# One 128x16 transpose of the row maxima in place of four of 128x4

### What is the reference?

```python
def attn(x):                                     # x: 32 x 512 x 256, H=8, DH=R=32
    xh = x.reshape(b_, s_, H, DH)
    q, k, v = lowrank(xh, Uq, Vq, bq), lowrank(xh, Uk, Vk, bk), lowrank(xh, Uv, Vv, bv)
    scores = jnp.einsum('bqhd,bkhd->bhqk', q, k) / DH ** 0.5
    return jnp.einsum('bhqk,bkhd->bqhd', softmax(scores), v).reshape(b_, s_, D)

def ffn(x):                                      # HIDDEN = 768
    h = silu(x @ wg.T) * (x @ wu.T)
    return h @ wd.T

x = layernorm(x + attn(x))
x = layernorm(x + ffn(x))
```

### What was edited?

The tile of the maxima is laid out by head and then by query tile, so that its sixteen columns are transposed at once to 16 partitions of 128 columns, where before there were four transposes to 4 partitions, each filling 128 of 512 columns. The high and low parts are 16x128 in place of 4x512. The two DMAs are not edited: they read the new tiles in the same order of elements and write the same two rows of `g_stack`.

```diff
-        neg_hi = sb("neg_hi", [GH, SEQ], F32R)
-        neg_lo = sb("neg_lo", [GH, SEQ], F32R)
+        neg_hi = sb("neg_hi", [GH * T, P], F32R)
+        neg_lo = sb("neg_lo", [GH * T, P], F32R)
...
-        row_neg = sb("row_neg", [P, NG, T, GH])
+        row_neg = sb("row_neg", [P, NG, GH, T])
...
-                for t in range(T):
-                    last = nc.tensor.transpose(ps_m[0:GH, 0, t * P:(t + 1) * P], row_neg[:, g, t, :], ident[:])
-                last.then_inc(negt_ready, 1)
+                nc.tensor.transpose(ps_m[0:GH * T, 0, 0:P], row_neg[:, g, :, :].rearrange("p j t -> p (j t)"),
+                                    ident[:]).then_inc(negt_ready, 1)
...
-                    nc.scalar.copy(neg_hi[:], ps_m[0:GH, 0, :]).then_inc(neghi_done, 1)
+                    nc.scalar.copy(neg_hi[:], ps_m[0:GH * T, 0, 0:P]).then_inc(neghi_done, 1)
...
-                    v.tensor_reduce(row_neg[:, g, q, j:j + 1], ps_s[:, q % 2, :], AX.X, ALU.max,
+                    v.tensor_reduce(row_neg[:, g, j, q:q + 1], ps_s[:, q % 2, :], AX.X, ALU.max,
                                     negate=True).then_inc(max_done, 1)
...
-                    v.tensor_tensor(neg_lo[:], ps_m[0:GH, 0, :], neg_hi[:].bitcast(F32), ALU.subtract).then_inc(neglo_done, 1)
+                    v.tensor_tensor(neg_lo[:], ps_m[0:GH * T, 0, 0:P], neg_hi[:].bitcast(F32), ALU.subtract).then_inc(neglo_done, 1)
```

### What did one profiled run look like?

One profiled execution on the slowest core, in us unless ns is written; L12 is line 12 of the kernel. 1 busy time (PEld: TensorE's weight loads), 2 busy tenths in 40 slices (PEclk: granted clock), 3 DMA queues, 4 the chain that ended last, 5 costly groups with the idle time before them and its releaser, 6 DMA issues.

```text
span 1812.5 us, 33440 instructions
## 1 busy us (share of the span) xinstructions
PE 1700.6 (94%) x9704; PEld 1117.6 (62%) x9704; DVE 1274.2 (70%) x2422; ACT 1141.0 (63%) x2122; POOL 1395.0 (77%) x903
## 2 busy tenths in 40 slices
PE   5677999999999999999999999999999999999986
PEld 4343666666666666666666666666666666666654
DVE  4655777776777777677777767777776777777744
ACT  1345676666676666666666666666666676666653
POOL 0246888887898788789878878987887898688883
PEclk9789999999999999999999999999999999999999
DMA  4544455445445544544554454455445445445300
GB/s 107 94 93 93 94 118 91 100 100 108 104 100 112 98 98 95 108 106 99 111 96 100 96 107 105 97 114 95 101 96 108 104 99 112 88 98 105 71 25 24
DMA packets 114068, 175.20 MB, mean 97 GB/s; under 512 B 16704, under 2 KB 51136, under 8 KB 113856
## 3 DMA queue, kind: packets, MB, share of 16 engines
q1 hardware_dynamic: 113856, 172.62, 45.6%
HBM read 53.02 MB, written 16.78 MB: 39 GB/s over the span
## 4 chain that ended last, share of the span: by engine, by line
PE 84%; DMA 5%; issue 4%; DVE 3%; POOL 3%; ACT 2%; SPq 0%; ACTq 0%; POOLq 0%; DVEq 0%
PE ps_f L696 17%; PE ps_st L621 14%; PE ps_s L599 13%; PE ps_pv L636 13%; PE ps_f L710 10%; DMA g_stack<-c_rows 5%; PE ps_m L667 3%; PE ps_m L647 3%; PE ps_m L566 2%; PE ps_m L678 2%; PE ps_m L609 2%; PE ps_m L657 1%; POOL hid_lo L446 1%; PE ps_m L586 1%; PE ps_m L587 1%
## 5 line engine op out<-in xcount | busy, mean ns | idle before, releaser
L1003 DVE TENSOR_REDUCE row_neg<-ps_s 128x1 f32<-128x512 f32 x1024 | 687.5, 679 | 281.4 <-PE ps_s L599 274.8
L821 ACT ACTIVATE probs<-ps_st 128x512 f32<-128x512 f32 x1024 | 599.1, 597 | 281.1 <-PE ps_st L621 232.4
L416 POOL TENSOR_TENSOR tile_sum<-tile_sum,probs 128x1024 f32<-128x1024 f32 x256 | 607.1, 2388 | 8.6 <-ACT probs L821 8.6
L621 PE MATMUL ps_st<-g_stack,k_stack 100*128 100x512 f32 x1024 | 454.7, 445 | 24.3 <-issue 23.9
L599 PE MATMUL ps_s<-k_stack,g_stack 98*128 98x512 f32 x1024 | 421.1, 412 | 43.2 <-issue 17.3
L696 PE MATMUL ps_f<-x_t,gu_hi 128*128 128x512 f32 x1536 | 424.0, 399 | 6.3 <-DVE tanh_g L1050 3.7
L412 POOL TENSOR_TENSOR tile_sum<-probs 128x1024 f32<-128x1024 f32 x128 | 303.3, 2391 | 102.4 <-ACT probs L821 72.9
L696 PEld LDWEIGHTS ps_f<-x_t,gu_hi 128*128 128x128 f32 x1536 | 287.2, 189 | 79.0 <-DVE tanh_g L1050 6.6
L621 PEld LDWEIGHTS ps_st<-g_stack,k_stack 100*128 100x128 f32 x1024 | 196.5, 192 | 220.6 <-issue 134.2
L636 PE MATMUL ps_pv<-probs,x_v 128*32 128x512 f32 x2048 | 277.0, 613 | 0.0
L446 POOL TENSOR_TENSOR hid_lo<-hid,hid_hi 128x512 fp32r<-128x512 f32 x192 | 245.9, 1287 | 15.6 <-ACT hid_hi L862 15.1
(11 more groups left out here) (113 smaller groups left out, 1712.4 us busy)
## 6 DMA issues: line engine op xcount, KB each, us to landing
k_stack<-xt SPq DMA_DIRECT2D x256, 128.0 KB, 2.5
g_stack<-gt_hi SPq DMA_DIRECT2D x128, 256.0 KB
x_a<-in_L_attn_x SPq DMA_DIRECT2D x32, 512.0 KB, 5.8
k_stack<-xt SPq DMA_DIRECT2D x256, 64.0 KB, 2.1
g_stack<-gt_lo SPq DMA_DIRECT2D x64, 256.0 KB
x_v<-in_L_attn_x SPq DMA_DIRECT2D x64, 256.0 KB, 4.3
x_r<-in_L_attn_x SPq DMA_DIRECT2D x32, 512.0 KB, 5.1
out_x<-x SPq DMA_DIRECT2D x32, 512.0 KB, 2.6
```

What stands on the lines that cost most here:

```text
L416: nc.gpsimd.tensor_tensor(total, total, probs[:, here % RING, heads, :], ALU.add).then_inc(add_done, 1)
L621: mm(ps_st[:, j % 2, :], k_stack[0:ROWS, slot, k * P:(k + 1) * P], g_stack[0:ROWS, slot, :], start=True, stop=True).then_inc(st_ready, 1)
L821: nc.scalar.activation(probs[:, here % RING, j, :], ps_st[:, j % 2, :], ACT.Exp).then_inc(exp_done, 1)
L1003: v.tensor_reduce(row_neg[:, g, q, j:j + 1], ps_s[:, q % 2, :], AX.X, ALU.max, negate=True).then_inc(max_done, 1)
```

### How long did it take before?

| | before |
|---|---|
| median of three runs | 1816.13 us (1814.16 to 1819.2) |
| profiled execution, its own time | 1814.32 us |
| span of the profile | 1812.5 us |
| granted TensorE clock, mean | 0.98 |
| PE busy (TensorE matmul) | 1700.6 us (94%) |
| POOL busy (GpSimd) | 1395.0 us (77%) |
| DVE busy (VectorE) | 1274.2 us (70%) |
| ACT busy (ScalarE) | 1141.0 us (63%) |
| share of PE in the chain that ended last | 84% |

### Did it help?

About level: a run takes 0.4% less time than it did.

The kernel with the change takes 1809.64 us (median of 20 runs, 1804.65 to 1816.69), the kernel before 1817.45 us (median of 20 runs). The ratio is 0.996, with a 95% interval of 0.995 to 0.9971: faster by about 8 us, where 20 were forecast. The profiled execution took 1807.13 us, its span is 1805.3 us, 7.2 us under that of before.

The account below looks back on a forecast made before the run. The prediction took TensorE, 94% busy and holding 84% of the chain, as the bound. Its 21 us saving less about 1 us net gave 20 us, hence 1796 us, range 1782 to 1811 us.

Parts of the forecast that it names:

- one transpose of sixteen columns: At the transpose of the maxima: estimated to cost what one of four columns did, 0.11 us.
- delay by the sixteen short pieces: Transfers of the maxima: landing 0.698 us later in 64 groups costs 45 us, giving 1840 us; slower by over 0.3%: 0.07.
- the main term: TensorE's transposes of the maxima: three of four removed, 64 groups x 0.33 = 21 us of TensorE's time given back.
- the 23.9 us of nine unexplained waits: TensorE ahead of the second pass: looked like waiting for the maxima; shorter copy and subtraction could save 11 us at most.
- the rows around one transpose: Chain rows showing four transposes between score product and feed-forward products, no idle time around them, 0.44 us per group.
- the waits for transfers: TensorE's waits for the maxima rows and c_rows (15.4 us): could swallow part of the saving; about 1 us net off.

### Why was the prediction wrong in size?

**What the forecast had right.** It expected a faster kernel, and one transpose of sixteen columns does cost what one of 128x4 did, 0.11 us. TensorE's busy time fell by 16.5 us. No delay by the sixteen short pieces exists: with pieces of that kind alone the kernel before kept its time (ratio 0.9987).

**The step that failed** is the main term, 64 groups x 0.33 us = 21 us, all taken as lying on the path because TensorE was busy for 94% of the span with no idle time around the transposes. The measured gain is 8 us. With only the three transposes taken away, and copies and transfers as before, the ratio was 0.9969, so it is TensorE's saved time itself that does not come through. Over 27 cycles of the profiled pair (a cycle is the 51 us of two groups of heads, with two transposes) 17.8 us should have gone and 3.4 did: 8.5 us were lost behind GpSimd's chain of work, and 5.9 at the turns of TensorE's loop, where TensorE waits for its own code.

**Away from the loop's turns GpSimd holds it back.** The second half of the down projection (L710, in the block of every second transpose) needs GpSimd's last `hid_lo`, the low part of the hidden tile. GpSimd's work towards it starts when VectorE's moments (mean and variance of a layer norm) are there. In the traces of before and after, one cycle each (start us, us, engine, what, idle before and its releaser), GpSimd has

```profile
997.31 0.20 POOL L432 TENSOR_TENSOR var_eps<-mean_var,eps 128x4 f32<-128x4 f32 x1 [1.06 <-DVE mean_var L1038]
...
1007.25 1.27 POOL L446 TENSOR_TENSOR hid_lo<-hid,hid_hi 128x512 fp32r<-128x512 f32 x1
```

```profile
1149.74 0.20 POOL L433 TENSOR_TENSOR var_eps<-mean_var,eps 128x4 f32<-128x4 f32 x1 [0.84 <-DVE mean_var L1038]
...
1159.66 1.27 POOL L447 TENSOR_TENSOR hid_lo<-hid,hid_hi 128x512 fp32r<-128x512 f32 x1
```

and TensorE's weight load for that product waits for it in both kernels:

```profile
1008.57 0.19 PEld L710 LDWEIGHTS ps_f<-wd_hi,hid_hi 128*128 128x128 f32 x1 [0.29 <-POOL hid_lo L446]
```

```profile
1160.98 0.19 PEld L710 LDWEIGHTS ps_f<-wd_hi,hid_hi 128*128 128x128 f32 x1 [0.36 <-POOL hid_lo L447]
```

From the end of GpSimd's wait for VectorE's moments to the end of the last `hid_lo` it is 1008.52 - 997.31 = 11.21 us before and 1160.93 - 1149.74 = 11.19 after. The second transpose of each cycle stands inside these 11 us on TensorE's side (in the trace after, at 1156.47), so what it saves is waited off 4.5 us later. Over the 18 cycles away from the loop's turns, the parts are, in us (X is the transpose in the first half of the blocks; means from the traces):

| kernel | X to the end of the wait for the moments | GpSimd to the end of `hid_lo` | from there to the next X | cycle |
|---|---|---|---|---|
| before | 18.24 | 11.28 | 21.93 | 51.44 |
| after | 17.99 | 11.29 | 21.97 | 51.25 |
| after, code moved | 17.99 | 11.36 | 21.98 | 51.33 |
| after, less GpSimd work ahead of the wait | 17.91 | 11.32 | 21.98 | 51.21 |
| before, less GpSimd work ahead of the wait | 18.25 | 11.31 | 21.94 | 51.49 |

Only the first column moved, by 0.25 to 0.34 us: that is the first transpose of the cycle. The second one's 0.33 us are lost in each cycle. TensorE's weight load for the down projection began 0.05 us after the end of `hid_lo` in every one of these cycles. In 14 of the 18, before and after alike, GpSimd had no gap ahead of a `hid_lo` in this stretch, and it took 11.19 to 11.25 us. Before the change TensorE's products ran on without idle time at this place, so the two engines were level: an earlier TensorE only waits. A later one is waited for: with a dearer product in place of the transposes, 0.31 us more per group, GpSimd had such a gap in all 18 cycles, the stretch took 11.66 us, and the cycle 52.13. This is the main cause away from turns: 0.19 us of 0.66 came through, 8.5 us were lost over 18 cycles. It is read from the traces; a kernel with less GpSimd work inside the 11 us was not tried. Taking 1.1 us of GpSimd's work away ahead of its wait left the time where it was (1808.83 us, ratio 0.9954), as a fixed 11.3 us behind that wait would have it.

**The grown wait for transfers is where the time shows, not the cause.** Ahead of the first pass TensorE waited 16.6 us between 200 and 1690 us after the change, and 7.3 before. A likely reason, not shown, is that the shorter code had moved the fetches of TensorE's code onto other DMA issues of SyncE: 34 of the 72 issues that met a fetch after the change took 0.2 to 1.3 us longer than others of their kind. With the code moved by 168 waits that run once, this wait fell to 9.3 us, TensorE waited for `hid_lo` more often (2.1 us in 8 places in place of 1.3 in 3), and the cycle was no shorter: 51.33 us.

**At the turns of the loop nothing was gained at all.** The forecast took the 23.9 us of nine unexplained waits for waits on the maxima. All but the first are waits for TensorE's own code at the loop's eight turns: they recur about every 158 us, the trace has a fetch of code in each, and moving the code changed them, with no work changed. The eight took 21.8 us before and 25.2 after. In the three that took 3.66 to 4.09 us the trace has two fetches begun within 0.5 us of each other, and the granted clock was at 1.2 GHz for about 7 us behind them; in the other five, and in all eight before, one fetch, and they took 2.26 to 3.04 us. So a cycle with a turn went from 55.89 to 55.97 us where it should have lost 0.66, and 5.9 us of the saving were gone. That is one trace of each kernel, but the others agree: 56.30 to 57.35 us in the three more with one transpose per group and no code added ahead of the loop (all three long executions of their kernels), 55.20 to 55.83 in the four more with TensorE's old work. That the placement of the code can do this, and more, is shown by the kernel that only had its code moved: 1836.87 us (ratio 1.0094) against 0.996 for the change, with cycles of 58.50 us at the turns. The Trainium skill, in "Runtime: NRT & Kernel Launch", section "Instruction fetch mechanics", says that an engine's code comes in blocks of 16 KiB and that a taken branch to code outside the window waits for a fetch. The trace agrees: queue 8 carried 98 packets with 1.61 MB, about 16 KB each, and TensorE stood idle for 2.4 to 4.1 us at each of the eight turns.

**The uncertain rest.** The first 242 us, up to the 8th group, gave 3.9 us in the profiled pair, of which 7 x 0.33 = 2.3 can be the change; kernels with the same transposes differed by up to 9 us there. What decides this start stays open.

The mechanism of the forecast, less TensorE time, was right; the term was mis-sized because the rows around one transpose were taken for all 64. The other transpose of each pair has a wait for GpSimd 4.5 us behind it, and that wait was there before the change, 0.29 us at the weight load. The forecast also let the waits for transfers take about 1 us off; they were not what held the saving back.

### What carries over to other kernels?

An engine that is 94% busy is not the limit at every place: before a saving is multiplied by its count, follow each kind of place to the next wait for another engine, and ask whether that engine's chain gets shorter too. Adding 0.31 us to TensorE per group cost this kernel 21.6 us, while taking 0.33 us away brought about 8: a balanced pipeline pays in full for what is added and in part for what is taken away. In a loop on the chip, a change of the number of instructions also moves the code against its fetches, so small differences should be tested with the code moved before they are put down to the work.

### What did the runs show that was not expected?

- The place of TensorE's code alone is worth 1.3% here: the changed kernel had a ratio of 0.996, the same work with 168 waits ahead of the loop 1.0094. In that kernel TensorE ran dry twice at each turn, 2.43 and 2.40 us at one of them.
- A DMA issue of SyncE that meets a fetch of TensorE's code can take far longer: issues of 0.6 us took up to 1.9 us. In the changed kernel 34 of the 72 that met one took over 0.2 us longer than others of their kind, and none of the 863 that met none.
- Three transposes of 8x16 and their effect on the next product cost 0.35 us, no less than three of 128x4 over 128 columns (0.33 us). Here fewer instructions, not smaller ones, made the saving.
